# Loading x over two queues in smaller pieces, with six chunks' sums on ScalarE

### What is the reference?

```python
def _L0_conv_ref(x, w1, b1, w2, b2, cweight):
    h = einsum('bchw,oc->bohw', x, w1) + b1          # 64 -> 256 channels
    h = gelu(h)
    y = einsum('bchw,oc->bohw', h, w2) + b2          # 256 -> 64 channels
    # each 4x4 patch of y: rfft2, times cweight (per channel), irfft2
    return y

def _gn(v, G=32, eps=1e-5):                          # two channels to a group
    ...
    return (v - mean) / sqrt(var + eps)

x = x + _L0_conv_ref(_gn(x), ...)                    # x is (8, 64, 256, 256) float32
```

### What does the change do?

x is loaded in 8 pieces of four chunks, 14 of two and 4 of one, eight in flight, pieces of even number by SyncE's queue, of odd number by ScalarE's. The parameters are ordered anew: the small ones are loaded behind piece 1, W1 and W2 behind all of x in ScalarE's queue. SyncE starts the loads of `xo` only once the last two pieces of x have landed. The marks move. Six chunks (35, 39, 43, 47, 50, 51) get no bn_stats: ScalarE takes the sum and the sum of squares of their distance from the mean of the first 16 chunks, and GpSimd turns these into triples.

```diff
-PARTS = (HID, SETS * C, SETS, 1, SEL, CL, P, POS)
+PARTS = (SETS, 1, SEL, CL, P, POS, HID, SETS * C)
+FEW = sum(PARTS[:-2])
-MARKS = (32, 48, 56)
-PIECES = [4] * 15 + [2, 1, 1]
+MARKS = (16, 40, 56)
+PIECES = [4] * 8 + [2] * 14 + [1] * 4
+IN_FLIGHT = 8
+QUEUES = 2
+FIRST_SHARED = 9
+SHARED = [35, 39, 43, 47, 50, 51]
+OWN = [c for c in range(CHUNKS) if c not in SHARED]
-IN_FLIGHT = 4
...
+def slot(c):
+    return HALF_CHUNK * sum(own < c for own in OWN) + (len(SHARED) if c == CHUNKS else 0)
...
         @block.sync
-            for piece in range(IN_FLIGHT):
+            for piece in range(0, len(LOADS), QUEUES):
+                if piece >= IN_FLIGHT:
+                    sp.wait_ge(x_in[piece % IN_FLIGHT], 16 * (piece // IN_FLIGHT))
                 load(piece)
-            for piece in range(IN_FLIGHT, len(LOADS)):
-                sp.wait_ge(x_in[piece % IN_FLIGHT], 16 * (piece // IN_FLIGHT))
-                load(piece)
+            for piece in range(len(LOADS) - QUEUES, len(LOADS)):
+                sp.wait_ge(x_in[piece % IN_FLIGHT], 16 * (piece // IN_FLIGHT + 1))
             for n in range(RING):
                 load_sums(n)
...
         @block.gpsimd
-            pool.wait_ge(small_in, 16)
+            pool.wait_ge(few_in, 16)
...
+            pool.wait_ge(shares_done, 1)
+            nc.gpsimd.tensor_scalar(means[:], distances[:], 1 / CW, None, ALU.mult).then_inc(share_mean, 1)
+            pool.wait_ge(share_mean, 1)
+            nc.gpsimd.tensor_tensor(distances[:], distances[:], means[:], ALU.mult).then_inc(share_square, 1)
+            nc.gpsimd.tensor_scalar(shares[:, :, 1], means[:], ncentre[:], None,
+                                    ALU.subtract).then_inc(shares_ready, 1)
+            pool.wait_ge(share_square, 1)
+            nc.gpsimd.tensor_tensor(shares[:, :, 2], squares[:], distances[:],
+                                    ALU.subtract).then_inc(shares_ready, 1)
...
         @block.scalar
-            act.dma_start(small[:], smalls).then_inc(small_in, 16)
+            def share(k):
+                c = SHARED[k]
...
+                nc.scalar.activation(spare_of(2 * k), image[:, c], ACT.Identity, bias=ncentre[:],
+                                     accum_out=distances[:, k:k + 1])
+                return nc.scalar.activation(spare_of(2 * k + 1), image[:, c], ACT.Square, bias=ncentre[:],
+                                            accum_out=squares[:, k:k + 1])
+            load(1)
+            act.dma_start(small[:, :FEW], smalls[:, :FEW]).then_inc(few_in, 16)
+            for piece in range(1 + QUEUES, IN_FLIGHT, QUEUES):
+                load(piece)
             act.wait_ge(nhalf_ready, 1)
             nc.scalar.activation(spare[:], nhalf[:], ACT.Gelu)
+            load(IN_FLIGHT + 1)
...
             last.then_inc(wconv_ready, 1)
+            for piece in range(IN_FLIGHT + 1 + QUEUES, len(LOADS), QUEUES):
+                load(piece)
+                if piece == FIRST_SHARED + IN_FLIGHT:
+                    act.wait_ge(ncentre_ready, 1)
+                of = piece_of(piece - IN_FLIGHT)
+                for c in range(of.start, of.stop):
+                    if c in SHARED:
+                        done = share(SHARED.index(c))
+                        if c == SHARED[-1]:
+                            done.then_inc(shares_done, 1)
+            act.dma_start(small[:, FEW:], smalls[:, FEW:]).then_inc(weights_in, 16)
...
         @block.vector
             def condense(first, mark):
                 gather(early[:], first, mark - first)
+                if mark == MARKS[0]:
+                    V.tensor_scalar(ncentre[:], early[:, 0:1], -1.0, None, ALU.mult).then_inc(ncentre_ready, 1)
...
             def moments():
+                dve.wait_ge(shares_ready, 2)
                 gather(members[:, 0, 1:], MARKS[-1], CHUNKS - MARKS[-1])
...
                 for c in range(first, first + chunks):
-                    done = V.bn_stats(stats[:, HALF_CHUNK * c:HALF_CHUNK * (c + 1)], image[:, c])
-                    if c >= CHUNKS - PACED:
+                    if c in SHARED:
+                        continue
+                    done = V.bn_stats(stats[:, slot(c):slot(c) + HALF_CHUNK], image[:, c])
+                    if c in OWN[-PACED:]:
                         done.then_inc(counted, 1)
...
             dve.wait_ge(rstd_ready, 1)
+            dve.wait_ge(weights_in, 16)
```

More of the change, by code:

```diff
@@ L125, in program @@
         scaled = sb("scaled", [CH * FREQS, CL, POS])
-        stats = sb("stats", [P, CHUNKS * HALF_CHUNK, TRIPLE])
+        stats = sb("stats", [P, slot(CHUNKS), TRIPLE])
+        ncentre = sb("ncentre", [P, 1])
+        distances = sb("distances", [P, len(SHARED)])
+        means = sb("means", [P, len(SHARED)])
+        squares = sb("squares", [P, len(SHARED)])
         members = sb("members", [P, NI * 2, TRIPLE])
@@ L136, in program @@
         ends = [sum(PARTS[:n + 1]) for n in range(len(PARTS))]
-        w1, w2, b1, b2, sel, cw, alpha, beta = (small[:, e - n:e] for e, n in zip(ends, PARTS))
+        b1, b2, sel, cw, alpha, beta, w1, w2 = (small[:, e - n:e] for e, n in zip(ends, PARTS))
         w2 = w2.rearrange("p (s c) -> p s c", s=SETS)
@@ L143, in program @@
         zps = ps("zps", [P, NI, CW])
-        small_in = sem("small_in")
+        few_in = sem("few_in")
+        weights_in = sem("weights_in")
         x_in = [sem(f"x_in{n}") for n in range(IN_FLIGHT)]
@@ L152, in program @@
         counted = sem("counted")
+        ncentre_ready = sem("ncentre_ready")
+        shares_done = sem("shares_done")
+        shares_ready = sem("shares_ready")
+        share_mean = sem("share_mean")
+        share_square = sem("share_square")
         nmean_ready = sem("nmean_ready")
@@ L165, in program, with piece_of @@
         z_added = sem("z_added")
+        def piece_of(piece):
+            first, chunks = LOADS[piece]
+            return slice(first, first + chunks)
+        shares = stats[:, slot(CHUNKS) - len(SHARED):]
         def turned(c):
@@ L199, in load @@
             def load(piece):
-                first, chunks = LOADS[piece]
-                of = slice(first, first + chunks)
+                of = piece_of(piece)
                 sp.dma_start(image[:, of], x[:, of]).then_inc(x_in[piece % IN_FLIGHT], 16)
@@ L269, in copy_y, with load, spare_of @@
                                              bias=b2[:, 0:1]).then_inc(ycopied, 1)
-            act.dma_start(small[:], smalls).then_inc(small_in, 16)
+            def load(piece):
+                if piece >= IN_FLIGHT:
+                    act.wait_ge(x_in[piece % IN_FLIGHT], 16 * (piece // IN_FLIGHT))
+                of = piece_of(piece)
+                act.dma_start(image[:, of], x[:, of]).then_inc(x_in[piece % IN_FLIGHT], 16)
+            def share(k):
+                c = SHARED[k]
+                def spare_of(n):
+                    kept, a = divmod(n, NI)
+                    return hid[:, kept, a] if kept < KEPT else ysb[:, kept - KEPT, a]
+                nc.scalar.activation(spare_of(2 * k), image[:, c], ACT.Identity, bias=ncentre[:],
[6 more added lines that the diff above has]
+                load(piece)
             act.wait_ge(nhalf_ready, 1)
             nc.scalar.activation(spare[:], nhalf[:], ACT.Gelu)
-            act.wait_ge(small_in, 16)
+            load(IN_FLIGHT + 1)
+            act.wait_ge(few_in, 16)
             act.wait_ge(taps_ready, 1)
@@ L307, in gather @@
             def gather(out, first, chunks):
-                behind = HALF_CHUNK * (first + chunks)
-                from_ = HALF_CHUNK * first - (1 if first else 0)
+                behind = slot(first + chunks)
+                from_ = slot(first) - (1 if first else 0)
                 dve.drain()
@@ L319, in condense @@
                 gather(early[:], first, mark - first)
-                triple = stats[:, HALF_CHUNK * mark - 1]
-                V.memset(triple[:, 0:1], mark * CW)
+                if mark == MARKS[0]:
+                    V.tensor_scalar(ncentre[:], early[:, 0:1], -1.0, None, ALU.mult).then_inc(ncentre_ready, 1)
+                count = CW * sum(own < mark for own in OWN)
+                triple = stats[:, slot(mark) - 1]
+                V.memset(triple[:, 0:1], count)
                 V.tensor_copy(triple[:, 1:2], early[:, 0:1])
-                V.tensor_scalar(triple[:, 2:3], early[:, 1:2], mark * CW, None, ALU.mult)
+                V.tensor_scalar(triple[:, 2:3], early[:, 1:2], count, None, ALU.mult)
             def moments():
+                dve.wait_ge(shares_ready, 2)
                 gather(members[:, 0, 1:], MARKS[-1], CHUNKS - MARKS[-1])
@@ L365, in _ @@
             V.memset(members[:, :, 0:1], 1.0)
+            V.memset(shares[:, :, 0], CW)
             for piece, (first, chunks) in enumerate(LOADS):
@@ L497, in convolve_step @@
                 last.then_inc(z_ready, 1)
-            pe.wait_ge(small_in, 16)
+            pe.wait_ge(few_in, 16)
             pe.wait_ge(scaled_ready, 1)
@@ L524, in _ @@
```

(5 more changed lines are left out.)

### Where does the old version spend its time?

One profiled execution on the slowest core, in us unless ns is written; L12 is line 12 of the kernel. 1 busy time (PEld: TensorE's weight loads), 2 busy tenths in 40 slices (PEclk: granted clock), 3 DMA queues, 4 the chain that ended last, 5 costly groups with the idle time before them and its releaser, 6 DMA issues.

```text
span 315.3 us, 6584 instructions; the slowest of 8 cores (313.5 to 315.4 us)
## 1 busy us (share of the span) xinstructions
PE 265.6 (84%) x2942; PEld 108.0 (34%) x2942; DVE 165.6 (53%) x252; ACT 174.9 (55%) x167; POOL 2.1 (1%) x6
## 2 busy tenths in 40 slices
PE   0200068999999999999999999999999999999990
PEld 0000066833333333333333333333333333344470
DVE  0687979903444333344333366666666555474372
ACT  1300000088877778877787866666666665557710
POOL 0100000100000000000000000000000000000000
PEclk9999999999999999999999999999999999999996
DMA  7999999900000000000000035898898887898846
GB/s 177 300 339 340 336 337 305 304 5 2 2 0 2 0 2 3 0 2 0 2 0 2 2 133 156 258 271 258 268 266 256 257 264 241 194 356 220 201 181 241
DMA packets 12556, 51.11 MB, mean 162 GB/s; under 512 B 1392, under 2 KB 1392, under 8 KB 10608
## 3 DMA queue, kind: packets, MB, share of 16 engines
q1 hardware_dynamic: 12384, 50.34, 51.9%
q10 hardware_dynamic: 144, 0.36, 0.4%
HBM read 33.91 MB, written 16.78 MB: 161 GB/s over the span
## 4 chain that ended last, share of the span: by engine, by line
PE 79%; DMA 13%; DVE 4%; issue 1%; DVEq 1%; SPq 0%; ACT 0%
PE hps L423 35%; PE yps L439 26%; DMA image<-x 13%; PE zps L439 9%; PE yps L460 4%; PE hps L506 2%; DVE stats L372 2%; PE zps L460 1%; DVE image L362 1%; PE zps L476 1%; DVE image L346 1%; SPq L202 0%; DVEq L311 0%; PE hps L495 0%; DVE early L312 0%
## 5 line engine op out<-in xcount | busy, mean ns | idle before, releaser
L254 ACT ACTIVATE hid<-hps,small 128x1024 f32<-128x1024 f32 x127 | 139.1, 1116 | 87.3 <-PE hps L423 87.3
L423 PE MATMUL hps<-image,w1scaled 64*64 64x512 f32 x1016 | 128.0, 592 | 0.0
L346 DVE STREAM_TRANSPOSE image<-ysb 128x512 f32<-128x512 f32 x64 | 64.1, 1046 | 116.4 <-ACT ysb L264 114.0
L439 PE MATMUL yps<-hid,small 64*64 64x512 f32 x768 | 92.8, 589 | 0.0
L423 PEld LDWEIGHTS hps<-image,w1scaled 64*64 64x64 f32 x1016 | 37.4, 133 | 69.8 <-issue 65.1
L439 PEld LDWEIGHTS yps<-hid,small 64*64 64x64 f32 x768 | 29.6, 133 | 52.8 <-issue 51.3
L372 DVE BATCH_NORM_STATS2 stats<-image 128x6 f32<-128x512 f32 x64 | 39.2, 679 | 15.3 <-DMA image<-x 15.3
L506 PE MATMUL hps<-wconv 128*128 128x128 f32 x124 | 19.9, 320 | 30.4 <-DVE stats L372 30.4
L264 ACT ACTIVATE ysb<-yps,small 128x1024 f32<-128x1024 f32 x23 | 25.6, 1113 | 26.7 <-issue 26.7
L439 PE MATMUL zps<-hid,small 64*64 64x512 f32 x256 | 33.2, 589 | 0.0
L506 PEld LDWEIGHTS hps<-wconv 128*128 128x128 f32 x124 | 17.9, 218 | 33.7 <-issue 30.6
(11 more groups left out here) (41 smaller groups left out, 39.3 us busy)
## 6 DMA issues: line engine op xcount, KB each, us to landing
image<-x SPq DMA_DIRECT2D x15, 1024.0 KB, 12.5
sums<-xo SPq DMA_DIRECT2D x24, 512.0 KB, 6.8
out<-sums SPq DMA_DIRECT2D x24, 512.0 KB, 6.2
image<-xo SPq DMA_DIRECT2D x8, 512.0 KB, 8.9
out<-image SPq DMA_DIRECT2D x4, 512.0 KB, 4.6
out<-image SPq DMA_DIRECT2D x8, 256.0 KB, 4.0
image<-x SPq DMA_DIRECT2D x1, 512.0 KB, 11.5
image<-x SPq DMA_DIRECT2D x2, 256.0 KB, 8.1
```

The lines of the kernel that those rows point to most:

```text
L254: nc.scalar.activation(hid[:, u % KEPT], h_of(u), ACT.Gelu, bias=b1[:, u % SETS:u % SETS + 1]).then_inc(gelu_done, 1)
L346: V.transpose(turned(TWO * j + a), ysb[:, j % 2, a]).then_inc(transposed, 1)
L423: last = T.matmul(h[there, i], w1scaled[own, s * C:(s + 1) * C], image[own, TWO * j + a], start=True, stop=True)
L439: last = T.matmul(y[own, h], w2[there, s], hid[there, u % KEPT, i], start=s == 0, stop=s == SETS - 1)
```

### What were the times without the change?

| | before |
|---|---|
| median of 3 runs | 316.33 us (316.17 to 316.57) |
| the profiled execution's own time | 317.24 us |
| its span, slowest core (all cores) | 315.4 us (313.5 to 315.4) |
| TensorE busy | 265.6 us, 84% |
| VectorE busy | 165.6 us, 53% |
| ScalarE busy | 174.9 us, 55% |
| chain that ended last | PE 79%, DMA 13%, DVE 4% |
| chain: image<-x | 13% |
| issue to landing of a load of 1024 KB of x | 12.5 us, median |
| HBM read, written | 33.91 MB, 16.78 MB |

### What did the forecast say?

The prediction took the load of x, with saturated DMA engines, to bound the path where the change acts. It summed 0.8 + 0.8 - 0.5 = 1.1 us, so 316.3 becomes 315.2 us, range 313.2 to 316.7.

### What happened to the run time?

The edit hardly moved the run time (+0.39%).

| | before | changed |
|---|---|---|
| median of six runs | 316.20 us | 317.55 us (five undisturbed runs 317.27 to 317.79) |
| ratio | 1 | 1.0039, 95% interval 1.0028 to 1.0049 |
| the profiled execution's own time | 317.24 us | 317.51 us |
| its span, slowest core (all cores) | 315.4 us (313.5 to 315.4) | 315.7 us (313.7 to 315.7) |

What follows compares the result with a forecast made beforehand.

Steps and rivals of the forecast that it cites:

- The tail behind the last landing of x: End of the load stage: the work behind the last landing stays about 1.2 us, two chunks, as the last two pieces land together.
- The start of the load: Near 5.6 to 9.4 us, low rates lose about 1.6 us; less small data ahead and a second queue may win 0.8 us.
- VectorE is close behind but not the bound: Load stage: four chunks cost VectorE 2.47 us, its last fours begin 2.7 us apart; taking six chunks mostly lengthens its waits.
- Behind that the chain is TensorE alone: Behind the last statistics only TensorE is on the chain, so the load stage's gain, 1.1 us in sum, reaches the end whole.
- W1 and W2 behind x, 0.8 us: Load stage: moving these 0.26 MB behind x, at 340 GB/s, takes 0.8 us off.
- 0.5 us for more one-chunk pieces: End of the load, 52.5 to 56.3 us: if small rows cause the lower rate, two more one-chunk pieces cost about 0.5 us.
- The strongest way to the other side: Loading of x: smaller pieces run 5% below the plateau, 1.25 us lost, the start wins nothing, ending at 317.2; slower 0.12.

### Why was the prediction wrong?

The prediction forecast 315.2 us, range 313.2 to 316.7; measured were 317.55 (0.39% above before, interval 0.28 to 0.49). The main cause is the second queue: it made VectorE start later and wait for pieces in the first half of the load, and x landing earlier at the end no longer helped. The changed kernel with all of x on SyncE's queue has a mean span of 314.0 us over the cores that kept the full clock in the second stage (standard error 0.2), as before, against 314.9 with two queues, although TensorE's clock still fell at the end of the first stage on all cores. The kernel before with its loads spread over two queues, and the loads of `xo` held back as in the change, took 0.94% more (0.74 to 1.15), 3.1 us, at a granted clock of 1.00. A second cause, which the prediction put at nothing without a reason, is TensorE's clock; its share is smaller in the mean and not settled.

- **The tail behind the last landing of x stays about 1.2 us, since what counts is when the last chunk lands.** This step failed first. In the mean of eight cores x landed at 55.8 and 56.5 us in two traces of the changed kernel, 57.4 before; but the statistics ended 2.7 us behind the landing in both, before 1.2, and W1 was scaled at 61.8 and 62.5 us, before 61.9 (and at 61.2 in a trace with the loads and statistics of before). With one queue in the changed kernel the tail was 1.1 us. x did land early; nobody was there to use it.
- **The start of the load, 0.8 us to be won by less small data and a second queue.** The time moved the other way, as the 3.1 us above show. With two queues the first pieces of both land together: the first statistic started at 10.8 us in the mean of the cores, before at 9.2, and at 8.0 with one queue and W1 and W2 behind x. In the changed kernel both queues got about as many packets (105 and 111 from 12 to 15 us), but ScalarE's were in part short rows of small data (0.22 MB against 0.73), so its next piece of x came late, VectorE takes pieces in order, and stood for 3.5 us before 21.90 us. The Trainium skill, "DMA: Bandwidth & Descriptors", section "Queues, rings and completion order", says that each DMA engine goes round the queues by packets; the nearly equal packet counts agree.
- **"VectorE is close behind but not the bound."** True of the kernel before, where it waits for x to the end, false behind the change. In the kernel before with two queues all of x had landed by 57.20 us on the slowest core while the statistics ended at 61.98. Taking six chunks from VectorE was to cover this; putting them back moved its last statistic to 58.2 us in the mean, between the 57.8 and 58.5 of the two traces without them, so their worth to VectorE does not show. The sums themselves were in time: ScalarE was done with them by 52.4 us and GpSimd by 53.5, and VectorE wanted them at 59.1.
- **"Behind that the chain is TensorE alone, so what the load stage gives passes to the end one for one."** This took TensorE to be ready when W1 is, and failed on some cores. TensorE runs pacing products, one pair for each chunk that VectorE counts, and the change took six chunks out of that count and let the rest come in bursts: two chunks, a wait of 1.1 us, two chunks, a wait of 1.7 us. The granted clock then fell from 1.00 to 0.50, on all eight cores, between 50 and 61 us. At half clock the last 25 pacing products (50 rows) took 8.66 us and ended 1.15 us after W1 was ready on the slowest core. The kernel before, with ten of its pacing products left out so that TensorE stood still in much the same places and nothing else changed, lost 0.31% (0.20 to 0.42), 1 us, and showed the same 50 rows in 8.63 us: so the clock can cost that much. In the changed kernel its share is less sure. The mean lateness against W1 is only 0.2 us, and in its second trace the slowest core was not late against W1 at all. With twelve more products in the two longest gaps the clock stayed at 1.00 on all cores, and the only one of its six runs that did not take about 345 us took 316.33 us, level with before; but with all 64 chunks on VectorE the clock stayed at 1.00 on seven of eight cores and the mean span was 314.6 us, still above the 314.0 of before. The Trainium skill, "TensorE: Matmul & The Clock Gate", Part 1, gives the two states as 1.2 GHz when idle and 2.4 GHz when busy; the granted clock of 0.50 and 1.00 in these rows agrees.
- **W1 and W2 behind x, 0.8 us.** Right in mechanism, somewhat too large: alone on the kernel before it measured 0.57 us, ratio 0.9982 (0.9972 to 0.9992). It is in the changed kernel too, under the losses.
- **0.5 us for more one-chunk pieces.** Not tried alone. The rate near the end was 260 to 277 GB/s, where the kernel before had 244 to 258.
- **The strongest way to the other side** was given as small pieces that load below the full rate; x landed earlier, so it was not that.

What stays open is how the 1.2 us divide. Of the 1.0 us by which the mean spans differ (314.9 against 313.9), the traces show 0.2 to 0.3 as TensorE's lateness against W1; the rest, by subtraction, is W1 being ready later, an estimate, as two traces of one kernel differ by 0.7 us there. The slowest core sets the time, so lateness on single cores can weigh more than its mean. With one queue and a kept clock together, the cores averaged 314.2 us with an error of 0.25, beside 313.9: too rough to say whether the changed kernel could be made to win that way.

### What carries over to other kernels?

A second queue added no rate to DMA engines that were full, but it changed when the pieces landed: the first ones later, and in pairs. A consumer with little slack that takes them in order turned an early wait into a late end, so ask of a load when its first pieces land and not only its last. Where filler products keep TensorE's clock, find what paces them, and ask of every change to that engine's work where TensorE will now stand still; the price comes at the handover, when the filler queued at half clock is still running. Move bytes that nobody needs yet behind the load that everyone waits for: that part alone was worth 0.57 us.

### What did the runs show of the hardware that was not expected?

- Two queues that were both full got nearly equal counts of packets, not of bytes: 119 and 110 packets carried 0.84 and 0.38 MB, 105 and 111 carried 0.73 and 0.22 MB.
- TensorE busy for 2.02 and then 2.37 of 4 us went with a fall of the granted clock to 0.50; at 0.50 it passed 20 MATMUL rows of 128 x 128 in 4 us, at 1.00 it passed 37.
- Ten products fewer on TensorE made a kernel 0.31% slower.
